# Register loads moved ahead of the scatter matmuls, and longer 16-bit clearings between indirect gathers, in a graph network kernel

### Which function is being tuned?

```python
def gcn_conv(h, W, b):                         # network 0, twice
    h = h @ W
    msg = h[src] * norm[:, None]
    return jax.ops.segment_sum(msg, dst, num_segments=n) + b
...
aggregated = jax.ops.segment_sum(x[src], dst, num_segments=num_nodes)      # network 1
...
for l in range(5):                             # network 2
    m = jax.nn.relu(h[src] + edge_attr)
    agg = jax.ops.segment_sum(m, dst, num_segments=n)
    ...
# network 3, twice
alpha = jnp.einsum('ehc,ehc->eh', q[dst], k[src] + e) / jnp.sqrt(C)
w = softmax of alpha over the edges of one dst
out = jax.ops.segment_sum((v[src] + e) * w, dst, num_segments=n) + x @ Ws + bs
```

### Which lines change?

In `_mixed`, the sixteen register loads for the next two legs are issued before the scatter of legs 0 and 4 instead of after it. At legs 2 and 6 no scatter stands in that place, so their order is as before. The tile `c.idle` becomes 16 bits wide and three times as long: a clearing in `_mixed` now writes 384 numbers of 16 bits on each of 32 partitions, and one in `_converse` 128 numbers of 16 bits, both instead of 128 numbers of 32 bits.

```diff
-    c.idle = sb("idle", [32, GROUP - 1, P])
+    c.idle = sb("idle", [32, GROUP - 1, 3 * P], BF16)
...
                         if r < GROUP - 1:
-                            e.memset(c.idle[:, r, :], 0.0)
+                            e.memset(c.idle[:, r, 0:P], 0.0)
...
                 for k in range(LEGS):
+                    if k % 2 == 0:
+                        hop = hops_of(i, h, k // 2)
                     if k in PLACES:
                         scatter(i, h * PER + PLACES.index(k))
-                    if k % 2 == 0:
-                        hop = hops_of(i, h, k // 2)
                     leg(i, h, k, hop[k % 2 * LEG:(k % 2 + 1) * LEG])
```

### What did one profiled run look like?

The page is one execution under the profiler, slowest core; times in us unless marked ns, Lnnn a source line. Parts: engine busy times, 40 slices in busy tenths (PEclk is TensorE's granted clock), DMA queues, the critical chain, the costliest instruction groups (busy, mean ns, idle before and its releaser), DMA issues. The chain is left out here.

```text
span 10410.5 us, 261796 instructions
## 1 busy us (share of the span) xinstructions
PE 7128.7 (68%) x61807; PEld 6108.7 (59%) x61808; DVE 5557.7 (53%) x14938; ACT 4612.5 (44%) x11428; POOL 7090.6 (68%) x11106
## 2 busy tenths in 40 slices
PE   5636657758867887886886887887465666456565
PEld 3525545547756776775775775775355554355554
DVE  6735544444445555555555555556355557355557
ACT  0023333333335545545545455544455564455564
POOL 2667677767777756765774774773777773777774
PEclk6568879979988998998998998998567678576777
DMA  1245543343436645655664664663455553455553
GB/s 44 77 121 156 156 119 95 95 117 116 116 98 196 192 145 174 193 176 148 193 192 130 192 192 129 193 191 98 144 158 159 157 168 101 130 159 158 159 166 103
DMA packets 1224482, 1511.26 MB, mean 145 GB/s; under 512 B 206845, under 2 KB 806433, under 8 KB 1207894
## 3 DMA queue, kind: packets, MB, share of 16 engines
q1 hardware_dynamic: 1016374, 1055.75, 32.8%
q0 software_dynamic: 207712, 450.99, 17.0%
HBM read 1276.37 MB, written 229.67 MB: 145 GB/s over the span
## 5 line engine op out<-in xcount | busy, mean ns | idle before, releaser
L1978 POOL DMA_INDIRECT rings<-rows_key,pick x2682 | 2668.3, 995 | 998.1 <-POOL pick L1972 688.0
L2105 PE MATMUL wide<-bigDEF,bigC 128*128 128x128 bf16 (+2 forms) x32256 | 1955.9, 222 | 406.5 <-DVE bigC L2189 150.1
L2105 PEld LDWEIGHTS wide<-bigDEF,bigC 128*128 128x128 bf16 x32256 | 1805.6, 104 | 576.7 <-issue 523.0
L2000 ACT ACTIVATE rings<-iota,pairs 128x128 f32<-128x128 f32 x3576 | 1171.2, 390 | 2155.5 <-PE part L2070 2109.8
L1233 POOL DMA_INDIRECT bigDEF<-rows_key_value,idx x1664 | 1692.7, 1017 | 567.8 <-POOL idx L1227 335.2
L2070 PE MATMUL part<-rings 128*128 128x128 f32 (+1 forms) x7152 | 1175.1, 307 | 888.0 <-DVE bigDEF L2216 398.1
L2216 DVE TENSOR_TENSOR bigDEF<-bigDEF,part 128x128 f32 (+1 forms) x3576 | 1015.2, 284 | 1334.9 <-PE part L2070 757.0
L2070 PEld LDWEIGHTS part<-rings 128*128 128x128 f32 (+1 forms) x7152 | 993.6, 198 | 997.6 <-issue 916.1
L1978 POOL DMA_INDIRECT rings<-rows_hidden,pick x894 | 879.9, 984 | 334.2 <-POOL pick L1972 229.4
L1343 PE MATMUL part<-bigB,rings 128*128 x3328 | 758.5, 399 | 342.8 <-DVE bigDEF L1430 230.2
L2127 PE MATMUL lump<-bigDEF,bigC 128*128 128x256 f32 x3840 | 962.3, 395 | 23.1 <-DVE bigDEF L2177 22.6
(11 more groups left out here) (426 smaller groups left out, 11123.1 us busy)
## 6 DMA issues: line engine op xcount, KB each, us to landing
bigC<-sheaf_hots SPq DMA_DIRECT2D x1152, 256.0 KB
rings<-in_attr SPq DMA_DIRECT2D x2235, 64.0 KB
bigC<-sheaf_attr SPq DMA_DIRECT2D x120, 1024.0 KB
walk_value<-bigDEF SPq DMA_DIRECT2D x416, 256.0 KB
rings<-walk_value SPq DMA_DIRECT2D x416, 256.0 KB
rings<-sheaf_steps SPq DMA_DIRECT2D x192, 256.0 KB
sheaf_hots<-bigC SPq DMA_DIRECT2D x192, 256.0 KB
bigB<-sheaf_hots SPq DMA_DIRECT2D x192, 256.0 KB
```

Source lines behind the costliest of these rows:

```text
L1978: e.indirect_dma_start(gbuf[:, draw(n), r, 0:width], None, table, bass.IndirectOffsetOnAxis(ap=c.pick[:, draw(n), r:r + 1], axis=0)).then_ ...
L2000: e.activation(to[:, r, :], c.iota[:, :], ACT.Abs, bias=c.relL[:, bass.ds(q * BUNCH + r, 1)], scale=-1.0).then_inc(c.near.sem, 1)
L2105: last = e.matmul(to, hot, terms, start=x < LOT and x % batch == 0 and j == 2, stop=x >= MARCH - LOT, skip_group_check=True)
```

### How fast was the old version?

| | |
|---|---|
| time, median of 3 | 10419.21 us (10408.5 to 10419.99) |
| the profiled execution | 10412.34 us, span 10410.5 us |
| busy, share of the span | PE 68%, PEld 59%, DVE 53%, ACT 44%, POOL 68% |
| clearings in `_mixed` (L1982) | 2384, 545.8 us busy |
| clearings in `_converse` (L1237) | 1248, 275.8 us busy |
| gathers in `_mixed` (L1978) | 3576, in two tables |
| gathers in `_converse` (L1233) | 1664, 1692.7 us busy |
| granted TensorE clock, mean | 0.807 of full speed |

### Did it help?

The kernel now needs 4.2% more time.

| | before | after |
|---|---|---|
| time, median of 8 | 10415.26 us (10408.5 to 10422.34) | 10855.99 us (10847.26 to 10861.86) |
| span of the profiled execution | 10410.5 us | 10857.4 us |

The ratio is 1.0422, 95% interval 1.0411 to 1.0433: the change costs 440.7 us.

The account below looks back on a forecast made before the run. It took GpSimd's own order of copy, gather and issue to pace the eight passes: 506 us of longer clearings, less 25 us hidden, gave 10419 + 481 = 10900 us, 8 times in 10 between 10330 and 10960 us.

Parts of the forecast that it names:

- GpSimd sets the pace, and nothing hides a longer clearing: In the eight passes, GpSimd never gets ahead; gathers waited only 3.6 us for TensorE and start 0.16 us after a clearing.
- The price by the number: Clearings of the passes: at 0.83 ns a number each grows by 212 ns, 2384 of them by 506 us.
- by the byte: Clearings: +53 ns each in the passes (+127 us), -53 ns in the attention network (-66 us), giving 10480 us.
- The allowance for hidden gathers: At a pass's start, other work hides a few gathers, so 25 us come off the longer clearings' cost.
- The register loads ahead of the scatter are worth about nothing: On TensorE in the passes, loads fill a wait for gathers; where the matmul queue hid them, moving costs about nothing.
- The way to the other side, 16-bit numbers cleared much faster: Clearings at a quarter of the time per number: 164 us off, 10255 us; chance of faster by over 0.2%: 0.25.

### Why was the prediction right?

The main cause of the measured outcome is GpSimd's own time. In the eight segment-sum passes this engine issues gathers one behind the other, and the kernel goes at its pace. The clearings between the gathers grew from 229 to 442 ns, 2384 of them by 508.7 us, and the kernel by 440.7 us (10415.26 to 10855.99 us). With the long clearings alone the kernel took 10851.15 us beside 10401.81 us for the kernel before, a ratio of 1.0423 against 1.0422 for the whole change; with the moved register loads alone the ratio was 1.0000 (0.9991 to 1.0009). Making the clearings short moves the time as well: with 8 numbers each, 132 ns, the kernel took 10207.66 us.

Point by point:

- **GpSimd sets the pace, and nothing hides a longer clearing.** Right, with the first of the eight passes as an exception in part: in the other seven GpSimd's gathers and copies had waited 3.6 us in all for TensorE. The prediction rested on a gap of 0.16 us that stayed when a clearing happened to take 0.26 instead of 0.23 us. It also stayed with clearings of 0.44 to 0.47 us. The prediction also read TensorE's 42.9 us in front of scatters as a wait for gathered rows. The row names VectorE, which stood behind its own wait for those rows, 85.0 us in the same stretch before and 116.7 us after the change.
- **The price by the number.** The prediction had two candidates, by the number (+212 ns) and by the byte (+53 ns), and held the first likelier without a row that showed it, so this step was a judgement and not a reading. Measured: +213 ns for 384 numbers of 16 bits, and no change (221 ns) for 128 numbers of 16 bits instead of 32 in the attention network. The term was 506 us, and 508.7 us were measured.
- **The allowance for hidden gathers.** The prediction took off 25 us for gathers at a pass's start that other work would hide. In the profiles the clearings grew by 508.7 us and the span by 446.9 us, so 62 us were taken up. This is the term that was mis-sized, and it had the wrong place. The prediction read that GpSimd waited 3.6 us for TensorE from the gathers' row. But the wait for a free buffer stands in the code ahead of the copy of the indices, not ahead of the gather, and the copy's row had 32.9 us of it, all in the first pass. That pass grew by 34.3 us where its clearings grew by 63.5 us. About 9 us more went into a wait for a store just behind that pass, which vanished, and up to 17.1 us into slightly shorter gathers and gaps. The time came out at 10856 us, 44 us under the predicted 10900 us, and 37 us of that are this term.
- **The register loads ahead of the scatter are worth about nothing.** Right: with the loads moved and the clearings left as they were the kernel took 10403.85 us beside 10401.81 us. With them moved, TensorE's idle time before the legs fell by 99.8 us and before the scatters rose by 87.8 us. That agrees with the reason given, that TensorE waits in these passes either way. The other half of the reason, that the queue of matmuls hid the loads before, no run tested, nor what the move would bring where TensorE sets the pace.
- **The way to the other side, 16-bit numbers cleared much faster.** No such speed exists here: at the same count the two widths take the same 221 ns.

### What carries over to other kernels?

Look for the engine that never waits for another one in the stage that is changed: an instruction on it costs its full duration times its count, however useless its result, and work moved about on another engine was worth nothing here. Before saying that it never waits, look for the wait at every instruction that can hold it, since a hold ahead of a small copy is put down to the copy and not to the gather behind it. For a clearing on GpSimd count the numbers on each partition, not bytes: from 128 to 384 numbers each cost about 0.83 ns, in 16 bits as in 32.

### What did the runs show of the hardware that was not expected?

The gap between two GpSimd instructions depends on what stands between the gathers. Two gathers in a row leave 0.30 us, and a gather behind a clearing 0.16 to 0.18 us, so a clearing of 8 numbers (0.13 us) costs nearly nothing: 10207.66 us with it, 10191.59 us with none, beside 10401.81 us with 128 numbers. The same is seen in the gather's own duration, 0.94 us behind another gather and 0.95 us behind a clearing. With no clearings, GpSimd's copies and gathers waited 85.1 us for TensorE instead of 36.6 us, so part of that gain is already held back there. Why the gap is shorter behind a clearing these runs do not show, nor what the clearings were put in for: every shorter one measured here made this kernel faster.
